# Diagonal column tiles and samples scaled first in the residue contraction, and paced transfers in the pattern layer

## The edit

In `residues` the samples of four of the eight images are scaled by VectorE and those of the other four by ScalarE, into two buffers. The second contraction is done only for the diagonal blocks of 32: for each image and part it is four matmuls, each with 32 columns of weights and 64 columns of data, put in the four column tiles of TensorE. The product fills 512 elements for each of the two residue parts in place of 2,048, and VectorE does the sum, which GpSimd did. The rows have four buffers, the first product four banks. TensorE's loop is unrolled. In `pattern_layer` the load of a half band is cut into four pieces, each issued after one of the four differences, each with a piece of a store, and TensorE's loop is unrolled too.

```diff
 def residues(net, source, scale_table, bias_table, g1, g2, coef):
     nc, ins = net.nc, net.ins
+    DEEP = 4
+    OWN = IMAGES // 2
+    BLOCK = P // GROUP
     with ExitStack() as local:
-        rows = net.sb(local, "rows", [P, 2, IMAGES, COLS])
-        xs = net.sb(local, "xs", [P, IMAGES, SUB])
+        rows = net.sb(local, "rows", [P, DEEP, IMAGES, COLS])
+        xs = net.sb(local, "xs", [P, 2, IMAGES, SUB])
         t_sb = net.sb(local, "t_sb", [P, 2, IMAGES, 2, KP])
         res = net.sb(local, "res", [P, CH, 2, MODES])
-        prod = net.sb(local, "prod", [P, 4, 2, 2, 2, KP])
-        acc = net.sb(local, "acc", [P, 4, 2, 2, 2, KP])
-        mask = net.sb(local, "mask", [P, KP])
-        t_ps = net.ps(local, "t_ps", [P, 2, 2, 2, KP])
-        o_ps = net.ps(local, "o_ps", [P, 4, 2, 2, KP])
-        consts, t_ready, t_kept, o_ready, weighted, added, sampled = (net.sem(local, k) for k in (
-            "consts", "t_ready", "t_kept", "o_ready", "weighted", "added", "sampled"))
-        cleared = net.sem(local, "cleared")
-        loaded = [net.sem(local, f"loaded{j}") for j in range(2)]
+        prod = net.sb(local, "prod", [P, 2, 2, IMAGES * 2 * BLOCK])
+        acc = net.sb(local, "acc", [P, 2, IMAGES, 2, BLOCK])
+        block_coef = net.sb(local, "block_coef", [P, IMAGES, 2, BLOCK])
+        mask = net.sb(local, "mask", [P, BLOCK])
+        t_ps = net.ps(local, "t_ps", [P, 4, 2, 2, KP])
+        o_ps = net.ps(local, "o_ps", [P, 2, IMAGES, 2, BLOCK])
...
-            def load(t):
-                for j in range(2):
-                    wait_past(sp, sampled, (2 * (t - 1) + j + 1))
-                    for b in range(IMAGES):
-                        src = source[:, b // GROUP, CH * (b % GROUP) + 2 * t + j, :]
-                        src = src.rearrange("r (y z w) -> r y z w", z=2, w=COLS)[:, :, 0, :]
-                        sp.dma_start(rows[:, j, b, :], src).then_inc(loaded[j], 16)
-            pipeline(sp, PAIRS, [(0, load)])
+            def load(t, j):
+                wait_past(sp, sampled_v, DEEP * (t - 1) + j + 1)
+                wait_past(sp, sampled_a, DEEP * (t - 1) + j + 1)
+                for b in range(IMAGES):
+                    src = source[:, b // GROUP, CH * (b % GROUP) + DEEP * t + j, :]
+                    src = src.rearrange("r (y z w) -> r y z w", z=2, w=COLS)[:, :, 0, :]
+                    sp.dma_start(rows[:, j, b, :], src).then_inc(loaded[j][b // OWN], 16)
+            pipeline(sp, ROUNDS, [(0, lambda t, j=j: load(t, j)) for j in range(DEEP)])
+        def column(t, j, b):
+            return bass.ds(b * CH + DEEP * t + j, 1)
         @block.vector
         def _(dve):
             v = nc.vector
             def sample(t, j):
-                dve.wait_ge(loaded[j], 128 * t + 128)
-                wait_past(dve, t_ready, 4 * (2 * t + j))
-                for b in range(IMAGES):
-                    col = b * CH + 2 * t + j
-                    last = v.tensor_scalar(xs[:, b, :], rows[:, j, b, :].rearrange("p (x z) -> p x z", z=2)[:, :, 0],
-                                           scale_table[:, bass.ds(col, 1)], bias_table[:, bass.ds(col, 1)], ALU.mult, ALU.add)
-                last.then_inc(sampled, 1)
-            def weight(t, j, pairs):
-                i = 2 * t + j
-                for b in pairs:
-                    dve.wait_ge(o_ready, 4 * i + b + 1)
-                    wait_past(dve, added, 4 * (i - 1) + b + 1)
-                    for z in range(2):
-                        last = v.tensor_tensor(prod[:, b, z].rearrange("p c z (k q) -> p (c z) k q", q=MODES),
-                                               o_ps[:, b].rearrange("p c z (k q) -> p (c z) k q", q=MODES),
-                                               res[:, i, z, :].unsqueeze(1).unsqueeze(1).to_broadcast([P, 4, CH, MODES]),
-                                               ALU.mult)
-                    last.then_inc(weighted, 1)
+                i = DEEP * t + j
+                dve.wait_ge(loaded[j][0], 16 * OWN * (t + 1))
+                wait_past(dve, t_ready, 4 * (i - 1))
+                for b in range(OWN):
+                    last = v.tensor_scalar(xs[:, j % 2, b, :], rows[:, j, b, :].rearrange("p (x z) -> p x z", z=2)[:, :, 0],
+                                           scale_table[:, column(t, j, b)], bias_table[:, column(t, j, b)], ALU.mult, ALU.add)
+                last.then_inc(sampled_v, 1)
+            def weight(t, j):
+                i = DEEP * t + j
+                dve.wait_ge(o_ready, i + 1)
+                for z in range(2):
+                    last = v.tensor_tensor(prod[:, j % 2, z].rearrange("p (n q) -> p n q", q=MODES),
+                                           o_ps[:, j % 2].rearrange("p b z (k q) -> p (b z k) q", q=MODES),
+                                           res[:, i, z, :].unsqueeze(1).to_broadcast([P, BANK // MODES, MODES]), ALU.mult)
+                last.then_inc(weighted, 1)
+                v.drain()
+                flat = acc[:].rearrange("p c b z n -> p (c b z n)")
+                v.tensor_tensor(flat, flat, prod[:, j % 2].rearrange("p c n -> p (c n)"), ALU.add)
+            v.memset(acc[:], 0.0)
+            v.memset(coef, 0.0)
             dve.wait_ge(consts, 32)
-            v.memset(acc[:], 0.0).then_inc(cleared, 1)
-            pipeline(dve, PAIRS, [(2, lambda t: weight(t, 1, (0, 1))), (1, lambda t: sample(t, 1)), (2, lambda t: weight(t, 1, (2, 3))),
-                                  (1, lambda t: weight(t, 0, (0, 1))), (0, lambda t: sample(t, 0)), (1, lambda t: weight(t, 0, (2, 3)))])
...
+            for g in range(GROUP):
+                own = slice(QUAD * g, QUAD * g + QUAD)
+                v.tensor_tensor(coef[own].rearrange("p a z n -> p (a z) n")[:, :, own],
+                                block_coef[own].rearrange("p a z n -> p (a z) n"),
+                                mask[own].unsqueeze(1).to_broadcast([QUAD, 2 * IMAGES, BLOCK]), ALU.mult)
+            v.drain()
         @block.scalar
         def _(act):
-            def keep(t):
-                for j in range(2):
-                    i = 2 * t + j
-                    for b in range(4):
-                        act.wait_ge(t_ready, 4 * i + b + 1)
-                        wait_past(act, o_ready, 4 * (i - 2) + b + 1)
-                        nc.scalar.copy(t_sb[:, j, 2 * b:2 * b + 2], t_ps[:, b % 2]).then_inc(t_kept, 1)
-            pipeline(act, PAIRS, [(0, keep)])
+            a = nc.scalar
+            def sample(t, j):
+                i = DEEP * t + j
+                act.wait_ge(loaded[j][1], 16 * OWN * (t + 1))
+                wait_past(act, t_ready, 4 * (i - 1))
+                for b in range(OWN, IMAGES):
+                    last = a.activation(xs[:, j % 2, b, :], rows[:, j, b, :].rearrange("p (x z) -> p x z", z=2)[:, :, 0],
+                                        ACT.Identity, scale=scale_table[:, column(t, j, b)], bias=bias_table[:, column(t, j, b)])
+                last.then_inc(sampled_a, 1)
+            def keep(t, j):
+                i = DEEP * t + j
+                wait_past(act, o_ready, i - 1)
+                for b in range(4):
+                    act.wait_ge(t_ready, 4 * i + b + 1)
+                    a.copy(t_sb[:, j % 2, 2 * b:2 * b + 2], t_ps[:, b]).then_inc(t_kept, 1)
+            pipeline(act, ROUNDS, staged((1, keep), (2, sample)))
         @block.tensor
         def _(pe):
             m = nc.tensor
             def first(t, j):
-                i = 2 * t + j
-                pe.wait_ge(sampled, i + 1)
+                i = DEEP * t + j
+                pe.wait_ge(sampled_v, i + 1)
+                pe.wait_ge(sampled_a, i + 1)
                 for b in range(4):
-                    wait_past(pe, t_kept, 4 * i + b - 1)
+                    wait_past(pe, t_kept, 4 * (i - 1) + b + 1)
                     for k in range(2):
-                        last = m.matmul(t_ps[:, b % 2, k].rearrange("p z n -> p (z n)"), xs[:, 2 * b + k, :],
+                        last = m.matmul(t_ps[:, b, k].rearrange("p z n -> p (z n)"), xs[:, j % 2, 2 * b + k, :],
                                         g1[:, i].rearrange("p z n -> p (z n)"), start=True, stop=True)
                     last.then_inc(t_ready, 1)
             def second(t, j):
-                i = 2 * t + j
-                for b in range(4):
-                    pe.wait_ge(t_kept, 4 * i + b + 1)
-                    wait_past(pe, weighted, 4 * (i - 1) + b + 1)
-                    for k in range(2):
-                        dst = o_ps[:, b, k].rearrange("p z n -> p (z n)")
-                        m.matmul(dst, t_sb[:, j, 2 * b + k, 0, :], g2[:, i, 1:3].rearrange("p z n -> p (z n)"),
-                                 start=True, stop=False)
-                        last = m.matmul(dst, t_sb[:, j, 2 * b + k, 1, :], g2[:, i, 0:2].rearrange("p z n -> p (z n)"),
-                                        start=False, stop=True)
-                    last.then_inc(o_ready, 1)
```

(142 more changed lines are left out.)

4 lines of the change are left out of this document (removed).

## The computation

```python
# layer 1, on v = _gn(x), x of (8, 32, 256, 256); modes k, p = 0..3, q = 0..3
xs = v[:, :, ::2, ::2]                                  # 128 x 128 samples
alpha = jnp.fft.fft2(xs)
inv1 = 1.0 / (wp1[None] - lam1[:, None, None, None])    # (128, 32, 32, 4)
inv2 = 1.0 / (wp2[None] - lam2[:, None, None, None])
t1 = jnp.einsum('biox,oikp->bikpx', alpha, inv1)
res1 = jnp.einsum('bikpx,xikq,ikpq->bkpq', t1, inv2, res)
...   # res1 is then evaluated on the grid and added to x

# layer 3, on v = _gn(x)
neighbors = jnp.stack([xp[:, :, i:i + h, j:j + w] for i, j in offsets], axis=2)   # the 8 around each pixel
binary_codes = jax.nn.sigmoid(10.0 * (neighbors - center))
x = x + jnp.einsum('bcnhw,n->bchw', binary_codes, power_weights) / 255
```

## Where the time went without the edit

| what | number |
|---|---|
| median of three runs | 11536.18 us |
| the profiled execution's own time | 11557.16 us |
| its span in the profile | 11555.4 us |
| `residues`, from about 3520 to 4010 us: TensorE busy, passes | 384.56 us, 1536 |
| same stretch: VectorE, ScalarE, GpSimd busy | 311.04, 74.92, 297.83 us |
| same stretch: granted clock of TensorE, rate of the transfers | 0.90, 66 GB/s |
| `pattern_layer`, from about 10770 us to the end; in 11100 to 11400 us TensorE busy | 259.44 us |
| same 300 us: VectorE, ScalarE busy | 237.04, 248.25 us |
| same 300 us: granted clock, rate of the transfers | 0.94, 196 GB/s |

### Its profile

The page is one execution under the profiler, slowest core; times in us unless marked ns, Lnnn a source line. Parts: engine busy times, 40 slices in busy tenths (PEclk is TensorE's granted clock), DMA queues, the critical chain, the costliest instruction groups (busy, mean ns, idle before and its releaser), DMA issues. The chain is left out here.

```text
span 11555.4 us, 371019 instructions
## 1 busy us (share of the span) xinstructions
PE 9195.5 (80%) x157346; PEld 4633.0 (40%) x157346; DVE 9388.5 (81%) x10940; ACT 8357.7 (72%) x5451; POOL 298.0 (3%) x132
## 2 busy tenths in 40 slices
PE   0988789976657699688888888888888888888788
PEld 0333333334435577333333333333333333333454
DVE  6777656657776588699999999999999999998787
ACT  0555455546531144499999999999999999999688
POOL 0000000000004500000000000000000000000000
PEclk9999999998878899799999999999999999999899
DMA  7999799986642188555555555555555555554566
GB/s 282 252 257 256 210 248 261 265 221 258 270 175 67 52 277 271 123 106 109 104 103 105 108 103 102 109 105 102 104 110 103 104 105 107 104 103 90 160 199 177
DMA packets 1191273, 1840.17 MB, mean 159 GB/s; under 512 B 129953, under 2 KB 934945, under 8 KB 1119649
## 3 DMA queue, kind: packets, MB, share of 16 engines
q1 hardware_dynamic: 1189920, 1819.70, 62.6%
HBM read 734.71 MB, written 411.04 MB: 99 GB/s over the span
## 5 line engine op out<-in xcount | busy, mean ns | idle before, releaser
L1947 DVE SCALAR_TENSOR_TENSOR grown_ex<-ratio,ex 128x2048 f32<-128x2048 f32 x1024 | 2330.8, 2286 | 241.7 <-PE out L2080 127.1
L2080 PE MATMUL out<-ex,kan_basis 32*32 32x512 f32 x32768 | 1485.9, 642 | 574.0 <-DVE z L1929 304.8
L1825 ACT ACTIVATE ex<-ex 128x2048 f32<-128x2048 f32 x1024 | 1925.6, 1898 | 4.1
L2080 PE MATMUL out<-grown_ex,kan_basis 32*32 32x512 f32 x32768 | 1599.5, 643 | 52.2 <-DVE grown_ex L1947 51.3
L556 PE MATMUL conv<-uc,w 128*32 128x512 f32 x12288 | 1447.6, 597 | 16.4 <-DMA uc<-u 16.3
L1821 ACT ACTIVATE ex<-kin,offset 128x2048 f32<-128x2048 f32 x512 | 1017.3, 1994 | 67.0 <-PE out L2080 53.8
L463 ACT ACTIVATE v<-conv,cb 128x512 f32<-128x512 f32 x512 | 351.3, 686 | 922.1 <-PE conv L556 540.4
L2080 PEld LDWEIGHTS out<-ex,kan_basis 32*32 32x32 f32 x32768 | 399.0, 105 | 1090.4 <-issue 1023.5
L2080 PEld LDWEIGHTS out<-grown_ex,kan_basis 32*32 32x32 f32 x32768 | 545.2, 106 | 639.4 <-issue 544.8
L556 PEld LDWEIGHTS conv<-uc,w 128*32 128x32 f32 x12288 | 462.9, 109 | 754.9 <-issue 645.1
L2199 DVE TENSOR_TENSOR d<-xt 128x2313 f32<-128x2313 f32 (+2 forms) x256 | 621.8, 2494 | 149.3 <-PE acc L2256 149.0
(11 more groups left out here) (282 smaller groups left out, 16948.7 us busy)
## 6 DMA issues: line engine op xcount, KB each, us to landing
uc<-u SPq DMA_DIRECT2D x2048, 129.0 KB, 3.2
xt<-in_x SPq DMA_DIRECT2D x128, 1024.0 KB, 7.1
t<-v SPq DMA_DIRECT2D x128, 1024.0 KB, 8.7
back_k<-ku SPq DMA_DIRECT2D x1024, 128.0 KB, 5.1
xt<-in_x SPq DMA_DIRECT2D x32, 2048.0 KB, 7.7
xt<-t SPq DMA_DIRECT2D x64, 1024.0 KB, 6.5
tt<-t SPq DMA_DIRECT2D x64, 1024.0 KB, 10.5
x<-x SPq DMA_DIRECT2D x64, 1024.0 KB, 4.9
```

Of the source, the lines that this page charges most:

```text
L1825: a.activation(ex[:, j], ex[:, j], ACT.Exp, scale=-1.0).then_inc(exps, 1)
L1947: v.scalar_tensor_tensor(grown_ex[:, j % 2], ratio[:], LARGEST, ex[:, j], ALU.min, ALU.mult).then_inc(grown, 1)
L2080: last = m.matmul(out[rows(i), g, :], k["kan_basis"][rows(g), kind - 1, n, :], base[rows(g), cols(i)], start=(n == 0), stop=(n == BASES - ...
```

## Forecast, written ahead of the run

It took engines waiting for each other to bound the residue stage, with TensorE the limit afterwards, and TensorE's gaps to cost the pattern layer time. 11536 - 190 (residues) - 45 (pattern layer) = 11301 us; predicted 11300, range 11200 to 11400.

## Timing with the edit

Change in run time: -2.5%.

The changed kernel takes 11254.41 us (median of four runs, 11248.9 to 11261.64); the kernel before, in runs beside it, 11539.75 us. The ratio is 0.9752, with a 95% interval of 0.9735 to 0.9769, so 285 us less.

What follows compares the result with a forecast made beforehand.

Steps and rivals of the forecast that it cites:

- The kernel before waits for its samples, and the change takes GpSimd's sum off that chain: Residue stage: no engine busy throughout; TensorE stands 84 us for samples, VectorE 167 us; the stage should lose 190 us.
- TensorE is the limit afterwards, at 8.6 to 9 us a channel: Residue stage: first product 4.0 us plus second 4.6 us, VectorE 5.2 us; stage about 300 us with its ends.
- the term for the small passes: Residue stage, second product on TensorE: 128 small passes at 0.036 us each, 4.6 us a channel.
- The small passes don't overlap (the rival, 11626 us): Residue stage: 128 passes at about 0.11 us cost 14 us a channel, stage 580 us; chance of slower 0.04.
- Pattern layer, 45 us from paced transfers and the loop jump: Pattern layer: smaller, paced transfers and no loop jump take back about half of TensorE's idle time, taken as 45 us.
- The gaps that the prediction put on bursts of transfers and on the output move: Pattern layer: TensorE idles 78 us for nothing shown, 23 us for the output move, in gaps up to 3 us.
- The stages between stay as they are: Evaluation and window layer: never stated; the forecast sum has no term for them, only residue stage and pattern layer.

## Review

### Why the prediction was right, and where it was not

The prediction said 11300 us, range 11200 to 11400; the kernel takes 11254.4, against 11539.8 before. The main cause of the gain is the residue stage, 502 to 229 us, and two things make most of it: GpSimd's sum goes away from beside VectorE's samples, and the second product becomes narrow on TensorE. With GpSimd's sum left out of the kernel before, the stage took 373 us; with the narrow passes alone put into it, 487 us, and the whole kernel was no faster (11541.0 against 11540.7 us). With the changed kernel's second product at full width again the stage took 358 us. So the sum is worth 130 us, narrow passes 128 us in the new stage but 15 us in the old one, and everything else (samples on two engines, buffers, fewer multiplications) 15 us between the two. Whether narrow passes would bring their 128 us without that rest was not run.

- **The kernel before waits for its samples, and the change takes GpSimd's sum off that chain.** Right. But the prediction priced VectorE's samples at 0.66 us each in the new kernel too, and about half of that was the wait for a running GpSimd sum: without it a sample takes 0.34 us in the mean, and one that stood behind a sum took 2.39 us. It also left out what the wait did to TensorE: behind a stop of 3 us its first product ran at half speed (a granted clock of 0.50) for 3 us, and took 5.1 us a channel in place of 3.9 without the sums. Samples and clock together are 121 of the sum's 130 us.
- **TensorE is the limit afterwards, at 8.6 to 9 us a channel.** It has the most work, 182 of 221 us, but it is not what each channel waits for. In all 32 channels its first product starts 0.10 to 0.14 us behind the end of ScalarE's four samples, which ScalarE begins only after its last copy of the product before. That ring of first product, copy and samples takes 6.0 us, and 6.5 us in the mean, since ScalarE's samples often wait for their rows. TensorE has 5.7 us of work in it. The size was off by the term for the small passes: it took 0.036 us a pass from a group with 128 data columns; these have 64 and cost 0.0157 us, 2.0 us a channel in place of 4.6. For the first product the prediction took 4.0 us a channel, the mean cost of all passes before; it costs 3.7 us now and cost 5.1 us before, so that term came near by luck. The stage fell by 273 us where 190 were predicted.
- **The small passes don't overlap (the rival, 11626 us).** Refuted: a pass lasts 220 ns in the profile and one is done every 15.7 ns.
- **Pattern layer, 45 us from paced transfers and the loop jump.** It gave 65 us, and nearly all by the unrolled loop of TensorE: with both kernels issuing their transfers in bursts, unrolling took the layer from 826 to 748 us, and pacing them a further 5, which the medians don't set apart from none. The gaps that the prediction put on bursts of transfers and on the output move came in part once a turn of the loop: ahead of the first pass of a turn TensorE stood 37 us in all in the kernel before, and 28 us at one other place of the turn. Unrolled, TensorE stands 31 us less and its passes cost 43 us less, at a granted clock of 0.97 in place of 0.93. Of the 18 us by which the old layer was slower behind the new residue stage (826 against 808) the cause stays open.
- **The stages between stay as they are.** This unspoken step missed. The window layer, untouched, lost 53 us, and the evaluation gained 18. The loss comes from where VectorE's loop of that layer lies in VectorE's program: with 60 empty instructions ahead of it, as many as the change had removed, it fell from 6095 to 6042 us and the kernel took 11203.3 us. Why the evaluation is 18 us shorter was not tried; it is so in every kernel whose TensorE program of the residue stage is unrolled, and about a third of it (6 us) in the one that only lacks GpSimd's sum.

Of the sum: the profiled execution is 299 us shorter where 235 were predicted. The residue stage gave 83 us more, the pattern layer 20 and the evaluation 18; the window layer took back 53 and the stages ahead 5. The medians are 285 us apart. That the time came within 46 us of the forecast is partly luck, as the loss of 53 us, which the prediction did not have, stands against a gain that was foreseen too small.

### What to carry to other kernels

Before a change makes one engine's work smaller, look at what that engine waits for: here the smaller product alone brought nothing, as TensorE stood longer for the samples beside GpSimd's sum and then ran its other product at a lower clock; in the new stage it brought 128 us. The busiest engine need not be the one that sets the pace: look at what ended last ahead of it in each step. Price many small passes of matmul by their number and their columns, from a group of the same width and count, or take the nearest as an upper bound. When a stage without any change becomes slower, compare one turn of its loop in both traces, and look for a standstill that comes once a turn; the profile may put it down to another engine.

### What the runs showed of the hardware

- A VectorE operation from SBUF to SBUF waits for a running GpSimd `tensor_tensor` to end (2.39 in place of about 0.3 us); one that reads PSUM and one SBUF table beside it does not (0.68 us, as ever).
- 128-row, 32-column, 64-data passes in the four column tiles run one per 15.7 ns, though each lasts 220 ns and its weight load 110 ns. With 128 data columns the nearest group of the kernel before took 36 ns, with 512 it took 118 ns.
- A loop cost its engine a standstill at its turns. VectorE's loop of the window layer (352 instructions in one turn of the trace) stood once a turn, 4.5 to 5.1 us in two kernels and 5.7 to 7.4 us in the one with 60 instructions fewer ahead of it. TensorE's loop of the pattern layer (1,152 passes a turn) stood 1.9 to 3.2 us at the start of 14 of its 15 turns and at a second place; unrolling it was worth 78 us or 5.2 us a turn, standing and lower clock together. The Trainium skill, "Runtime: NRT & Kernel Launch", section "Instruction fetch mechanics", says that a taken branch to a page outside of the window held (512 instructions, 2048 for TensorE, refilled by 256) has to fetch it first. The trace agrees in that the stop comes once a turn and changes with the position; that it is the fetch itself was not shown by a run here.
- TensorE was granted the lower clock where it had stood: 0.50 from 3706 to 3709 us behind 2.98 us of standing, and 1.00 at the same place of a channel where it had stood 0.17 us. With the narrow passes alone it was 0.72 in place of 0.90 over the residue stage, with 251 in place of 385 us busy in 490, and 0.98 to 0.99 in the kernels without GpSimd's sum.
